# Attention with a per-batch bias, on one core: another order of the opening, with the bias of five query tiles made by TensorE

## The diff under test

The host packs the embedding table and the stages into one small tensor, which SyncE loads first, ahead of the queries and the keys of tile 0; ScalarE issues no DMA any more. GpSimd copies the table from it into a cleared tile. TensorE makes the bias of tiles 0 to 4 by one-hot matmuls (four tiles of batch 0, the first of batch 1), VectorE adds that of tiles 0 and 1, and the bias load of batch 1 leaves out its first tile. VectorE rounds the first block of keys (the high part) and makes all four low parts of the keys of batch 0, two of which GpSimd made before; GpSimd's first bias addition now waits for the low queries of tile 1. SyncE issues the moves of the probabilities of tile 0 before the load of the first values, and those of tile 1 before the queries of tiles 5 to 7. The first transpose and the first high probabilities stand earlier in the order of VectorE and ScalarE. TensorE makes the high x high and low x high parts of the values of tiles 0 and 1 first, and then the high x low parts of both. Steady-state steps are unchanged.

```diff
@@ -23,18 +23,20 @@
 FIRST_Q = 2
-POOL_K = (0, 2)
+FIRST_BIAS = 5
+
+FIRST_K = 1
 OPENING = 6
...
@@ -73,11 +75,11 @@
     o_sb = sb("o_sb", [P, 4, D])
     bias = sb("bias", [P, 2, C, P])
-    embed_sb = sb("embed_sb", [P, S])
-    stage_i = sb("stage_i", [2 * STAGES, B], I32)
+    small_sb = sb("small_sb", [2 * STAGES, S + B], I32)
     stage_row = sb("stage_row", [1, B], I32)
     stage_f = sb("stage_f", [2 * STAGES, B])
-    onehot = sb("onehot", [P, 1])
+    onehot = sb("onehot", [P, 2])
+    embed_sb = sb("embed_sb", [P, C, P])
     own_i = sb("own_i", [2 * STAGES, 1], I32)
     own_f = sb("own_f", [2 * STAGES, 1])
     idle_sb = sb("idle_sb", [P, P])
...
@@ -251,35 +252,37 @@
             def load_first_queries(j):
                 sp.dma_start(q_sb[:, 0, j, :, :], x_first[j, :, :, :]).then_inc(first_q_loaded[j], 16)
+            sp.dma_start(small_sb[:, :], small).then_inc(small_loaded, 16)
+            load_first_queries(0)
             load_first_keys(0)
-            load_first_queries(0)
             load_first_keys(1)
             load_first_keys(2)
             load_first_queries(1)
             load_first_keys(3)
             load_first_queries(2)
             load_first_queries(3)
+
+
             load(sp, k_sb[:, 1, :, :], f_t, 1, 0, k_loaded[1])
-
             sp.dma_start(q_sb[:, 1, 0, :, :], x_t[1, :, 0, :, :]).then_inc(second_q_loaded, 16)
             sp.wait_ge(stage_ready, 1)
-            load_bias(0, 1)
+            row = sp.value_load(stage_row[0:1, 1:2], min_val=0, max_val=2 * STAGES - 1)
+            sp.wait_ge(exp_done, 1)
+            move_probabilities(0, 0)
             load(sp, v_sb[:, 0, :, :], f_p, 0, 0, v_loaded[0])
+            sp.wait_ge(exp_done, 2)
+            move_probabilities(0, 1)
             sp.dma_start(q_sb[:, 1, 1:, :, :].rearrange("p j n s -> p j (n s)"), x_t_rows[1, :, 1:, :]
                          ).then_inc(q_loaded[1], 16)
-            sp.wait_ge(exp_done, 1)
-            move_probabilities(0, 0)
-            sp.wait_ge(exp_done, 2)
-            move_probabilities(0, 1)
-            load(sp, x_sb[:, 0, :, :], x_p, 0, 0, x_loaded[0])
+            sp.dma_start(bias[:, 1, 1:, :], embed_rows[bass.ds(row, 1), :, P:]).then_inc(bias_loaded[1], 16)
             sp.wait_ge(exp_done, 3)
             move_probabilities(0, 2)
-            load(sp, v_sb[:, 1, :, :], f_p, 1, 0, v_loaded[1])
+            load(sp, x_sb[:, 0, :, :], x_p, 0, 0, x_loaded[0])
             sp.wait_ge(exp_done, 4)
             move_probabilities(0, 3)
-
-            sp.wait_ge(pool_klo_done, len(POOL_K))
-            sp.wait_ge(klo_done, C - len(POOL_K))
+            load(sp, v_sb[:, 1, :, :], f_p, 1, 0, v_loaded[1])
+
+            sp.wait_ge(klo_done, C)
             load(sp, k_sb[:, 0, :, :], f_t, 2, 0, k_loaded[0])
             sp.wait_ge(qlo_done, C)
             load(sp, q_sb[:, 0, :, :, :].rearrange("p j n s -> p j (n s)"), x_t_rows, 2, 0, q_loaded[0])
...
@@ -303,18 +306,26 @@
             pool.iota(own_i[:, :], pattern=[[0, 1]], base=-STAGES, channel_multiplier=1).then_inc(own_ready, 1)
             pool.memset(idle_sb[:, :], 0.0).then_inc(idle_ready, 1)
+            pool.wait_ge(embed_cleared, 1)
+            pool.wait_ge(small_loaded, 16)
+            pool.tensor_copy(embed_sb[:2 * STAGES, :FIRST_Q, :],
+                             small_sb[:, :FIRST_Q * P].bitcast(F32).rearrange("p (j s) -> p j s", s=P)
+                             ).then_inc(embed_ready, 1)
+            pool.wait_ge(embed_cleared, 2)
+            pool.tensor_copy(embed_sb[:2 * STAGES, FIRST_Q:, :],
+                             small_sb[:, FIRST_Q * P:S].bitcast(F32).rearrange("p (j s) -> p j s", s=P)
+                             ).then_inc(embed_ready, 1)
+
             def add_bias(m, c):
                 if not exists(m, c):
                     return
                 b, j = c // C, c % C
-                if opening(m, c, C - 1):
+                if opening(m, c, FIRST_BIAS - 1):
                     pool.wait_ge(bias_loaded[0], 16)
-                    pool.wait_ge(first_q_loaded[j], 16)
-                elif opening(m, c, C):
+                    pool.wait_ge(first_q_loaded[j] if b == 0 else second_q_loaded, 16)
+                elif opening(m, c, FIRST_BIAS):
                     pool.wait_ge(bias_loaded[1], 16)
-                    pool.wait_ge(second_q_loaded, 16)
-                elif opening(m, c, C + 1):
                     pool.wait_ge(q_loaded[1], 16)
                 elif j == 0:
                     wait(pool, bias_loaded[b % 2], m, 16, 16 * (b // 2 + 1))
@@ -335,13 +346,8 @@
                 low_values(m, c + LEAD_V_LO)
                 add_bias(m, c + LEAD_BIAS)
-            def low_first_keys(n):
-                pool.wait_ge(khi_done, n + 1)
-                pool.tensor_tensor(k_lo[:, 0, n, :], k_sb[:, 0, n, :], k_hi[:, 0, n, :].bitcast(F32), ALU.subtract
-                                   ).then_inc(pool_klo_done, 1)
-
-            for n in POOL_K:
-                low_first_keys(n)
+
+            pool.wait_ge(qlo_done, FIRST_Q)
             add_bias(0, 2)
             add_bias(0, 3)
             add_bias(0, 4)
...
@@ -415,48 +422,43 @@
                 high_values(m, c + LEAD_V_HI)
-            act.dma_start(stage_i[:, :], stage.rearrange("(n b) -> n b", n=1).broadcast_to([2 * STAGES, B])
-                          ).then_inc(stage_loaded, 16)
-            act.wait_ge(embed_cleared, 1)
-            act.dma_start(embed_sb[:2 * STAGES, :], embed).then_inc(embed_loaded, 16)
-
             act.wait_ge(probe_ready, 1)
             act.activation(probe[:, :], probe[:, :], ACT.Exp).then_inc(probe_ready, 1)
-            high_keys(0, 0)
             high_queries(0, 0)
             high_keys(0, 1)
-
-            act.wait_ge(bias_in_psum, 1)
-            act.activation(bias[:, 0, 1:, :], ps_bias[:, 1:, :], ACT.Copy).then_inc(bias_loaded[0], 16)
             high_keys(0, 2)
+
+            act.wait_ge(bias_in_psum, 2)
+            act.activation(bias[:, :, :, :].rearrange("p b c s -> p (b c) s")[:, FIRST_Q:FIRST_BIAS, :],
+                           ps_bias[:, :FIRST_BIAS - FIRST_Q, :], ACT.Copy).then_inc(bias_loaded[0], 16)
             high_keys(0, 3)
             high_queries(0, 1)
             exponentials(0, 0)
             high_queries(0, 2)
             high_queries(0, 3)
+            high_keys(0, 4)
             exponentials(0, 1)
-            high_keys(0, 4)
             high_keys(0, 5)
             high_keys(0, 6)
             high_queries(0, 4)
             exponentials(0, 2)
             high_keys(0, 7)
+            high_probabilities(0, 0)
             high_values(0, 0)
+            exponentials(0, 3)
             high_values(0, 1)
-            exponentials(0, 3)
-            high_probabilities(0, 0)
             high_values(0, 2)
             high_values(0, 3)
+            high_probabilities(0, 1)
             exponentials(0, 4)
-            high_probabilities(0, 1)
             high_queries(0, 5)
+            high_probabilities(0, 2)
             high_queries(0, 6)
-            high_probabilities(0, 2)
             high_queries(0, 7)
+            exponentials(0, 5)
+            high_probabilities(0, 3)
             high_values(0, 4)
             high_values(0, 5)
-            exponentials(0, 5)
-            high_probabilities(0, 3)
             high_values(0, 6)
             high_keys(0, 8)
             high_keys(0, 9)
@@ -486,7 +488,10 @@
             def low_keys(m, c):
                 if exists(m, c):
                     half, n = c // C % 2, c % C
-                    low(m, c, k_lo[:, half, n, :], k_sb[:, half, n, :], k_hi[:, half, n, :], klo_done, khi_done)
+                    if opening(m, c, 0):
+                        dve.wait_ge(first_khi_done, 1)
+                    low(m, c - FIRST_K, k_lo[:, half, n, :], k_sb[:, half, n, :], k_hi[:, half, n, :], klo_done,
+                        khi_done)
             def low_probabilities(m, c):
                 if exists(m, c):
@@ -540,29 +545,33 @@
                 inverse(m, c - LAG_SUM)
                 result(m, c - LAG_O)
-            dve.memset(embed_sb[:, :], 0.0).then_inc(embed_cleared, 1)
             dve.memset(probe[:, :], 0.0).then_inc(probe_ready, 1)
+            dve.memset(embed_sb[:, :FIRST_Q, :], 0.0).then_inc(embed_cleared, 1)
             dve.memset(onehot[:, :], 0.0).then_inc(setup_step, 1)
             dve.wait_ge(own_ready, 1)
             dve.tensor_copy(own_f[:, :], own_i[:, :]).then_inc(setup_step, 1)
-            dve.wait_ge(stage_loaded, 16)
-            dve.tensor_scalar(stage_f[:, :], stage_i[:, :], float(-STAGES), float(STAGES - 1), ALU.max, ALU.min
+            dve.memset(embed_sb[:, FIRST_Q:, :], 0.0).then_inc(embed_cleared, 1)
+            dve.wait_ge(small_loaded, 16)
+            dve.tensor_scalar(stage_f[:, :], small_sb[:, S:], float(-STAGES), float(STAGES - 1), ALU.max, ALU.min
                               ).then_inc(setup_step, 1)
             dve.wait_ge(setup_step, 3)
```

(110 more changed lines are left out.)

## The program it belongs to

```python
# x, f: (32, 512, 512) float32; stages: (32,) int32 in 0..5; embed: (6, 512) float32
bias = embed[stages][..., None]               # bias of a batch: one number per row s
q = x + bias                                  # (32, 512, 512)
attn = softmax(einsum('bsd,btd->bst', q, f), axis=-1)
out = x + einsum('bst,btd->bsd', attn, f)     # keys and values are the same tensor
```

## The kernel as it stood

| | kernel before |
|---|---|
| time, median of 3 runs | 712.42 us |
| time of the profiled execution | 711.85 us |
| its span in the profile | 710.0 us |
| TensorE matmul busy | 703.6 us (99%) |
| VectorE busy | 523.1 us (74%) |
| ScalarE busy | 366.0 us (52%) |
| GpSimd busy | 336.7 us (47%) |
| share of the chain that ended last | PE 97%, DVE 1%, DMA 1% |
| DMA | 209.70 MB, mean 295 GB/s |

### Its profile

One profiled execution on the slowest core, in us unless ns is written; L12 is line 12 of the kernel. 1 busy time (PEld: TensorE's weight loads), 2 busy tenths in 40 slices (PEclk: granted clock), 3 DMA queues, 4 the chain that ended last, 5 costly groups with the idle time before them and its releaser, 6 DMA issues.

```text
span 710.0 us, 11793 instructions
## 1 busy us (share of the span) xinstructions
PE 703.6 (99%) x3093; PEld 579.6 (82%) x3093; DVE 523.1 (74%) x904; ACT 366.0 (52%) x771; POOL 336.7 (47%) x262
## 2 busy tenths in 40 slices
PE   8999999999999999999999999999999999999998
PEld 5788888888888888888888888888888888888887
DVE  5797877777777767776777777777767776778675
ACT  5664555455445544554555455545544554455431
POOL 4675544535554355444554543554444545535520
PEclk9999999999999999999999999999999999999999
DMA  9999999999999999899999999999999999999835
GB/s 322 321 368 334 278 298 302 312 292 303 302 292 306 295 323 304 272 307 291 316 298 305 310 293 293 304 306 305 310 292 309 281 319 309 294 294 297 276 97 182
DMA packets 116271, 209.70 MB, mean 295 GB/s; under 512 B 12948, under 2 KB 78740, under 8 KB 100256
## 3 DMA queue, kind: packets, MB, share of 16 engines
q1 hardware_dynamic: 116208, 209.50, 95.3%
q10 hardware_dynamic: 48, 0.03, 0.0%
HBM read 142.37 MB, written 33.55 MB: 248 GB/s over the span
## 4 chain that ended last, share of the span: by engine, by line
PE 97%; DVE 1%; DMA 1%; SPq 0%; ACT 0%; issue 0%
PE ps_o L614 49%; PE ps_s L614 48%; DMA k_sb<-in_fside_first 1%; DVE k_lo L480 0%; DVE q_lo L480 0%; SPq L249 0%; SPq L252 0%; DVE negmax L502 0%; ACT k_hi L382 0%; DVE ps_pT L518 0%; ACT pT_hi L400 0%; DVE o_sb L531 0%; DVE rowinv L510 0%
## 5 line engine op out<-in xcount | busy, mean ns | idle before, releaser
L331 POOL TENSOR_TENSOR v_lo<-v_sb,v_hi 128x512 fp32r<-128x512 f32 x128 | 170.0, 1329 | 245.2 <-ACT v_hi L392 245.2
L407 ACT ACTIVATE p_sb<-ps_s,negmax 128x512 f32<-128x512 f32 x128 | 88.0, 688 | 323.2 <-DVE negmax L502 323.1
L324 POOL TENSOR_TENSOR q_sb<-q_sb,bias 128x512 f32<-128x512 f32 x126 | 168.5, 1338 | 100.6 <-DMA q_sb<-in_x_t 98.8
L502 DVE TENSOR_REDUCE negmax<-ps_s 128x1 f32<-128x512 f32 x128 | 88.5, 691 | 154.1 <-PE ps_s L614 154.1
L614 PE MATMUL ps_s<-k_hi,q_lo 128*128 128x512 f32 x512 | 137.7, 390 | 0.3 <-DVE q_lo L480 0.3
L614 PE MATMUL ps_s<-k_lo,q_hi 128*128 128x512 f32 x512 | 137.8, 390 | 0.1
L614 PE MATMUL ps_s<-k_hi,q_hi 128*128 128x512 f32 x512 | 137.8, 390 | 0.0
L614 PE MATMUL ps_o<-v_hi,pT_hi 128*128 128x512 f32 x512 | 136.9, 389 | 0.7 <-ACT pT_hi L400 0.7
L614 PE MATMUL ps_o<-v_lo,pT_hi 128*128 128x512 f32 x512 | 136.7, 388 | 0.0
L614 PE MATMUL ps_o<-v_hi,pT_lo 128*128 128x512 f32 x512 | 136.4, 388 | 0.0
L614 PEld LDWEIGHTS ps_o<-v_hi,pT_hi 128*128 128x128 f32 x512 | 95.9, 188 | 21.4 <-ACT pT_hi L400 1.1
(11 more groups left out here) (37 smaller groups left out, 300.2 us busy)
## 6 DMA issues: line engine op xcount, KB each, us to landing
v_sb<-in_fside SPq DMA_DIRECT2D x32, 1024.0 KB, 8.9
pb_sb<-p_sb SPq DMA_DIRECT2D x512, 64.0 KB, 5.1
x_sb<-in_x SPq DMA_DIRECT2D x32, 1024.0 KB, 8.2
out<-o_sb SPq DMA_DIRECT2D x127, 256.0 KB, 8.6
k_sb<-in_fside_t SPq DMA_DIRECT2D x31, 1024.0 KB, 8.9
q_sb<-in_x_t SPq DMA_DIRECT2D x30, 1024.0 KB, 8.9
bias<-in_embed_rows SPq DMA_DIRECT2D x31, 256.0 KB, 7.8
k_sb<-in_fside_first SPq DMA_DIRECT2D x4, 256.0 KB, 5.3
```

Of the source, the lines that this page charges most:

```text
L324: pool.tensor_tensor(tile, tile, rows, ALU.add).then_inc(q_ready, 1)
L331: pool.tensor_tensor(v_lo[:, half, n, :], v_sb[:, half, n, :], v_hi[:, half, n, :].bitcast(F32), ALU.subtract).then_inc(vlo_done, 1)
L407: act.activation(p_sb[:, c % 4, :], ps_s[c % 4][:, :], ACT.Exp, bias=negmax[:, c % 4:c % 4 + 1], accum_out=rowsum[:, c % 4:c % 4 + 1]).the ...
L502: dve.reduce_max(negmax[:, c % 4:c % 4 + 1], ps_s[c % 4][:, :], axis=AX.X, negate=True).then_inc(max_done, 1)
```

## A guess before measuring

TensorE bounds the kernel. Scores ending near 21.6 us, 5.5 us of value matmuls and 0.3 us of wait start tile 5 at 27.4 us instead of 29.70: 2.3 us won, less 0.3 us for small waits, gives 710.4 us (709.1 to 712.2).

## On the chip

| | before | changed |
|---|---|---|
| time, median of 13 runs each | 712.55 us (711.48 to 712.87) | 714.25 us (712.97 to 717.46) |
| time of the profiled execution | 711.85 us | 712.97 us |
| its span | 710.0 us | 711.1 us |
| TensorE matmul busy | 703.6 us | 704.3 us |
| VectorE busy | 523.1 us | 527.4 us |

What follows compares the result with a forecast made beforehand.

Steps and rivals of the forecast that it cites:

- TensorE bounds the kernel and only the opening can give time back: Whole kernel: TensorE sets the time, and only work before 29.70 us can shorten; from there the order is old.
- What is won before tile 5 should stay won to the end: From tile 5's start to the end: the order of work is unchanged, so the 2.3 us gained should last.
- The last keys land 0.4 us later, near 9.2 us: First loads: the small load sent ahead delays the last block of keys about 0.4 us, to near 9.2 us.
- 24 value matmuls take 5.5 us: Values of tiles 0 and 1: after scores end near 21.6 us, the transpose is ready; they end at 27.1 us.
- the sentence on the other side: Opening: values land 3 us later, both value tiles wait, it ends 1.5 us later, 713.9 us; slower had chance 0.10.
- GpSimd's bias addition comes next and costs 0.3 us of wait: Before tile 5: GpSimd adds its bias after the low values, costing 0.3 us; TensorE starts tile 5 at 27.4 us.
- 0.3 us had been taken off in advance: Start of tile 5: 0.3 us deducted from the expected 2.3 us gain for new small waits.

Runs made afterwards that it cites:

- the front part kept alone: Changed kernel with SyncE's old order and old places of transposes, high probabilities, first results; small load, TensorE bias, key parts, value matmul order stay new: 710.66 us.

## Looking back

### Why the prediction was wrong

The main cause of the slower time is the new order on SyncE together with the places of the transposes and high probabilities that go with it. The first values and the queries of tiles 5 to 7 are issued behind the exponentials and behind moves whose issue takes 0.6 us each. From 12 to 16.5 us the DMA queue moves 88 GB/s instead of 418, 5.00 MB instead of 6.03 MB have moved by 20 us, and from then on the queue is busy without a break (DMA share 1.03 or more in every stretch of 10 us to 60 us), so that at 60 us the megabyte is still missing. The bias of batch 2, issued near 27 us, lands after 12.4 us instead of 8.1, and TensorE stops near 42 and 49 us. The forecast was 710.4 us; measured were 714.25 us. With SyncE's order, the transposes and the high probabilities put back where they were, and all else of the change kept, the kernel took 710.66 us: this part of the change costs 3.6 us by the medians (3.3 us by the ratios, 1.0031 less 0.9985), the rest wins 1.8 us by the medians (1.1 us by the ratio). How much of the 3.6 us belongs to SyncE's order and how much to the places on VectorE and ScalarE was not separated.

The prediction, step by step:

- *TensorE bounds the kernel and only the opening can give time back.* TensorE was busy for 99% of the span in both kernels, and the front part kept alone won 1.8 us. But time could also be lost behind the opening, which this step leaves out.
- *What is won before tile 5 should stay won to the end.* This is the step that failed. It was read off a kernel whose queue had moved 6.03 MB by 20 us and 13.3 MB by 40 us, and then used for one that had moved 5.00 and 12.1. The changed kernel started tile 5 1.37 us ahead and ended its span 1.1 us behind, so 2.5 us were lost behind the opening. That the bytes have a part in it is shown: with 768 KB less to load and the same order of issue the kernel took 711.53 us, and the loss behind the opening was 1.4 us. With the queries of tiles 5 to 7 and the bias of batch 1 issued ahead of the first moves, 5.98 MB had moved by 20 us, and the loss fell to 1.1 us (span 709.8 us). With 13.4 MB moved by 40 us, in the kernel at 710.66 us, it was 0.1 us. The new order of issue put into the old kernel made it take 714.94 us.
- *The last keys land 0.4 us later, near 9.2 us.* In the profiled execution ScalarE took them up at 7.89 us, 0.9 us earlier than before. Other kernels with the same first loads took them up at 7.96 to 9.29 us, so the term was worth less than its own spread. Scores ended at 20.6 us, not 21.6; part of that is luck with the keys.
- *24 value matmuls take 5.5 us.* This step failed too. They took 7.1 us, from 21.27 to 28.33. The transpose was ready early, as forecast (16.66 us instead of 22.09), but high values were not: ScalarE had them from 20.50 us on, because their load was issued at 14.07 us instead of 7.10. The sum put this wait at nothing; it stood only in the sentence on the other side, as values that land 3 us later. It was 1.1 us of idle time in two pieces, and the three matmuls behind the second took 1.38 us instead of 0.68, since the high values still came one by one. Tile 5 started at 28.33 us against 27.4 forecast. With the old order of issue and the old places of the transposes it started at 28.29 us: the moves ahead of the values brought TensorE nothing.
- *GpSimd's bias addition comes next and costs 0.3 us of wait.* The addition came next, but it cost no wait: the high queries of tile 5 were ready at 28.14 us, and TensorE began with them at 28.33 us, when it was done with the values.

So of the 3.9 us between forecast and measured time, 2.5 us were lost behind the opening and 0.9 us in it; 0.3 us had been taken off in advance. The other 0.7 us lie between the profiled executions and the medians.

With the loads put back ahead of the moves and nothing else undone, the first transpose stood ahead of the low queries of tile 4 on VectorE and waited 2.64 us for its moves, and the kernel took 713.81 us, no clear gain on the change. The opposite half, the old places on VectorE and ScalarE with the new order of issue and the new front part, was not run.

The Trainium skill, page "DMA: Bandwidth & Descriptors", section "Queues, rings and completion order", says that all DMAs that one engine issues go through that engine's rings, whose descriptors are consumed in order. The trace agrees: a move of 64 KB took 11.20 us from issue to landing in the changed kernel with megabytes issued ahead of it, and the fastest moves of its first 70 us took 2.1 us.

The spread is a second, smaller part of the median. Of the changed kernel's 13 executions 7 ran at a mean granted clock of 1.000, taking 712.97 to 714.65 us with a median of 713.4 us, and 6 at 0.995 to 0.998, taking 714.05 to 717.46 us. Of 51 executions of the kernel before, 3 were under 1.000. So the median of all lies 0.9 us above that of the executions at full clock (714.25 less 713.4), which the profiled one, the fastest, does not show. That the lower clock makes this difference is not shown: with the loads ahead of the moves the fastest of ten executions (712.81 us) had a mean clock of 0.997. And at full clock the late stops vary too: with four more matmuls on zeros in TensorE's early waits, an execution at full clock took 714.28 us, its first late stop lasting 1.83 us instead of 0.63. Those matmuls did not settle what the clock costs (3 of 10 executions under 1.000, 713.82 us); this stays open.

### What to carry to other kernels

- In this kernel time won at the start stayed won where the DMA queue had moved as many bytes as before (13.4 MB by 40 us, 0.1 us lost), and not where it had moved fewer (12.1 MB, 2.5 us lost). Before counting a stage's gain, compare the megabytes moved up to it, and look for stretches of low columns in the DMA row.
- One issuing engine that waits for a computed result holds back every load behind it. Issue the loads that will be needed anyway ahead of such a wait, as far as their buffers are free, and price the issue of small transfers (0.6 us each here) as time in which nothing large is queued.
- Change the order of issue together with the in-order work that waits for it: the old order of issue with the new places of the transposes took 713.81 us, the old pair with the new front part 710.66 us.

### What the runs showed of the hardware

- A queue of loads at full share has little to spare: 1 MB missing at 20 us still showed at 49 us. By the means of the four stretches of 10 us, the changed kernel had moved 12.1 MB by 40 us and the one before 13.3 MB; the gap was still 1.1 MB at 60 us and was closed by 100 us.
- With the loads put back ahead of the moves, TensorE's granted clock fell to 0.50 (1.2 GHz) after a wait of 1.3 us at 6.7 us into the program, and stayed there for about 3 us: matmuls of 512 columns then started 0.42 us apart instead of 0.23. The Trainium skill, page "TensorE: Matmul & The Clock Gate", section "HAM oscillation — how this bites in real kernels", describes waits for DMA between groups of matmuls that let the clock fall to half. This execution agrees in the fall to half; the waits in that example are about 3 to 5 us, and the one here was 1.3 us.
- In the changed kernel with only the load of the first values put ahead of the moves, a wait of 1.07 us at the same place left the clock at 1.00, and so did a wait of 2.2 us at 42.6 us: it read 1.00 in every stretch from 42 to 52 us. The length of the wait alone does not tell whether the clock falls.
- Subtractions on VectorE with both operands in SBUF (low keys and low queries) took 0.66 to 0.69 us while GpSimd stood still. In stretches in which GpSimd worked they took up to 1.82 us, though some took 0.66 to 0.69 there as well. Low probabilities, whose first operand is in PSUM, took 0.67 to 0.69 us in both cases. With GpSimd held back until the low queries of tile 1 were done, these took 0.69 us instead of 1.77.
